# Routed experts in blocks of 128 rows instead of 256

**Trace summary.** The page is one execution under the profiler, slowest core; times in us unless marked ns, Lnnn a source line. Parts: engine busy times, 40 slices in busy tenths (PEclk is TensorE's granted clock), DMA queues, the critical chain, the costliest instruction groups (busy, mean ns, idle before and its releaser), DMA issues.

```text
span 708.6 us, 11212 instructions
## 1 busy us (share of the span) xinstructions
PE 539.1 (76%) x3257; PEld 423.3 (60%) x3258; DVE 338.9 (48%) x1352; ACT 231.3 (33%) x449; POOL 275.2 (39%) x381
## 2 busy tenths in 40 slices
PE   1089999899968848999999977725099999999200
PEld 0067676797636635667598755514089888888200
DVE  3465662154989427466236889502123222232173
ACT  1133433102434413343303433402044444444042
POOL 7200000001675446500001576673135656556493
PEclk9999998556979969999966997955589999999755
DMA  7520000000000131000000000111322222221382
GB/s 279 229 70 1 2 1 0 1 1 0 1 1 16 58 99 42 31 1 1 0 1 1 0 2 1 65 53 53 96 65 82 74 73 74 75 72 47 117 292 92
DMA packets 20639, 38.42 MB, mean 54 GB/s; under 512 B 4464, under 2 KB 10992, under 8 KB 20336
## 3 DMA queue, kind: packets, MB, share of 16 engines
q1 hardware_dynamic: 14832, 26.15, 11.4%
q0 software_dynamic: 4608, 9.58, 4.0%
q10 hardware_dynamic: 1152, 2.10, 0.8%
HBM read 21.88 MB, written 15.93 MB: 53 GB/s over the span
## 4 chain that ended last, share of the span: by engine, by line
PE 59%; DVE 14%; issue 11%; ACT 4%; POOL 4%; DMA 3%; SPq 2%; another core or an unknown queue 1%; POOLq 0%; ACTq 0%; DVEq 0%
PE pF L725 7%; PE pPQ L854 5%; PE pQKV L854 5%; PE pKV L672 4%; DVE MID L1111 3%; PE pF L610 3%; PE pQKV L812 3%; PE pPK L612 3%; PE pPK L610 3%; PE pPK L611 3%; DVE st L1101 2%; PE pF L612 2%; PE pF L611 2%; PE pF L685 2%; PE pPK L662 2%
## 5 line engine op out<-in xcount | busy, mean ns | idle before, releaser
L483 POOL TENSOR_TENSOR ve<-mv,eps 128x4 f32<-128x4 f32 x40 | 8.0, 201 | 271.0 <-DVE mv L1105 270.3
L572 POOL DMA_INDIRECT ys<-MID,PQT x80 | 77.7, 971 | 25.9 <-issue 25.3
L501 POOL DMA_INDIRECT xs<-PL,SLOT x64 | 62.3, 973 | 18.7 <-issue 18.6
L725 PEld LDWEIGHTS pF<-KVB,PQT 128*128 128x128 f32 x256 | 49.3, 299 | 1.5 <-ACT PQT L912 1.5
L725 PE MATMUL pF<-KVB,PQT 128*128 128x36 f32 x256 | 49.2, 374 | 1.0 <-DVE DS L1171 1.0
L1342 DVE TENSOR_SCALAR MID<-pPQ,PQT 128x128 f32<-128x128 f32 x40 | 12.2, 347 | 75.0 <-remote 44.7
L970 ACT ACTIVATE HT<-pPK,wunscale 128x512 f32<-128x512 f32 x32 | 21.1, 687 | 69.3 <-PE pPK L612 64.6
L854 PE MATMUL pPQ<-E,HT 128*128 x320 | 40.5, 280 | 3.6 <-ACT HT L1006 2.3
L812 PE MATMUL pQKV<-E,HT 128*128 128x128 f32 x256 | 36.0, 301 | 8.0 <-issue 4.7
L488 POOL TENSOR_TENSOR rs<-ve,halves 128x4 f32<-128x4 f32 x40 | 40.8, 1019 | 3.1
L854 PEld LDWEIGHTS pPQ<-E,HT 128*128 128x128 f32 x320 | 37.3, 191 | 7.5 <-issue 7.3
(11 more groups left out here) (235 smaller groups left out, 1326.9 us busy)
## 6 DMA issues: line engine op xcount, KB each, us to landing
PQT<-xs SPq DMA_DIRECT2D x40, 132.0 KB
MID<-ys SPq DMA_DIRECT2D x8, 512.0 KB, 4.4
PQT<-in_ew1T SPq DMA_DIRECT2D x1, 2304.0 KB, 10.2
E<-in_ew2T SPq DMA_DIRECT2D x1, 2304.0 KB, 9.6
X<-in_x SPq DMA_DIRECT2D x8, 256.0 KB, 7.2
HT<-in_ew1T SPq DMA_DIRECT2D x8, 256.0 KB, 3.7
sh<-PK SPq DMA_DIRECT2D x8, 256.0 KB, 2.0
PK<-sh SPq DMA_DIRECT2D x8, 256.0 KB, 3.9
```

The costliest lines, as they stand in the source:

```text
L501: eng.indirect_dma_start(xs, bass.IndirectOffsetOnAxis(SLOT[:, g, t, a:a + 1], 0), PL[:, g, t, a, :], None).then_inc(s_scat[g], 16)
L572: eng.indirect_dma_start(ys, bass.IndirectOffsetOnAxis(XS[q][:, t, ID_AT:ID_AT + 1].bitcast(U32), 0), Y[q][:, t, :], None).then_inc(s_ysc[ ...
L725: m = nc.tensor.matmul(pF[t // 2][:, a:a + w], PQT[:, g, c, t * P:(t + 1) * P], KVB[:, c * w:(c + 1) * w], start=True, stop=True)
```

**Starting point.**

| | before |
|---|---|
| median of 3 runs | 704.14 us (702.81 to 711.77) |
| the profiled execution's own time | 710.54 us |
| its span | 708.6 us |
| PE busy | 539.1 us (76%) |
| POOL busy | 275.2 us (39%) |
| DVE busy | 338.9 us (48%) |
| ACT busy | 231.3 us (33%) |
| block loads | 40, 132 KB each |
| result scatters (L572) | 80, 971 ns each |

**Reference program.**

```python
x = x + _layernorm(attention_layer(_layernorm(x)))
# mixture of experts on x_flat = _layernorm(x), T = 4096 tokens, D = 128, HIDDEN = 512
shared = silu(x_flat @ shared_w1.T) @ shared_w2.T
top_k_gates, top_k_idx = jax.lax.top_k(x_flat @ gate_w.T, 2)       # of 8 experts
gates = zeros((T, 8)).at[arange(T)[:, None], top_k_idx].set(softmax(top_k_gates, axis=1))
h = jnp.einsum('td,ehd->teh', x_flat, experts_w1)
expert_out = jnp.einsum('teh,edh->ted', silu(h), experts_w2)
x = x + _layernorm(shared + jnp.einsum('ted,te->td', expert_out, gates))
```

**Modification.** BW falls from 256 to 128. The number of blocks, rounded up to whole rounds of eight, goes from 40 to 72; the rows that they hold go from 10,240 to 9,216. Per block there is one transpose, one bank of four 128-column groups for the up-projection, one SiLU of 512 columns, one gating pass and one scatter, where there were two of each (the up-projection's twelve matmuls per block stay twelve, each half as wide). The banks of the up-projection and the SiLU outputs now form rings of four blocks instead of two. The filler and spare rows are halved too, and the tables of blocks grow with their number.

```diff
-BW = 2 * P
+BW = P
 NBLK = -(-(TOPK * B * S // BW + E - 1) // UNROLL) * UNROLL
...
-                    sp.dma_start(XS[q], xs[bass.ds(row, BW)].rearrange("(p a) w -> p a w", a=2)).then_inc(s_bx[q], 16)
+                    sp.dma_start(XS[q], xs[bass.ds(row, BW)]).then_inc(s_bx[q], 16)
...
-                    for t in range(2):
-                        eng.indirect_dma_start(ys, bass.IndirectOffsetOnAxis(XS[q][:, t, ID_AT:ID_AT + 1].bitcast(U32), 0),
-                                               Y[q][:, t, :], None).then_inc(s_ysc[q], 16)
+                    eng.indirect_dma_start(ys, bass.IndirectOffsetOnAxis(XS[q][:, ID_AT:ID_AT + 1].bitcast(U32), 0),
+                                           Y[q], None).then_inc(s_ysc[q], 16)
...
-                for t in range(2):
-                    m = nc.tensor.transpose(turned[q % 2][:, t * P:(t + 1) * P], XS[q][:, t, 0:D], ident[:])
-                m.then_inc(s_bT, 1)
+                nc.tensor.transpose(turned[q % 2][:, 0:BW], XS[q][:, 0:D], ident[:]).then_inc(s_bT, 1)
...
                 for c in range(EC):
-                    o = banks[q % 2 * 2 + c // 2][:, c % 2 * BW:(c % 2 + 1) * BW]
                     w = [v[:, bass.ds(ew, 1), c * P:(c + 1) * P].rearrange("p e h -> p (e h)") for v in (E1H, E1L)]
-                    m = three(o, w, [XBH[:, q % 2, :], XBL[:, q % 2, :]])
-                    if c % 2:
-                        m.then_inc(s_u, 1)
+                    m = three(banks[q % 4][:, c * BW:(c + 1) * BW], w, [XBH[:, q % 2, :], XBL[:, q % 2, :]])
+                m.then_inc(s_u, 1)
...
-                pe.wait_ge(s_si, 2 * k + 2)
-                h = HT[:, q % 2 * 2:q % 2 * 2 + 2, :].rearrange("p a (c s) -> p (a c) s", s=BW)
-                for t in range(2):
-                    for c in range(EC):
-                        w = E2[:, bass.ds(ew, 1), c, :].rearrange("p e d -> p (e d)")
-                        m = nc.tensor.matmul(outs[q % 2][:, t * P:(t + 1) * P], h[:, c, t * P:(t + 1) * P], w,
-                                             start=(c == 0), stop=(c == EC - 1))
+                pe.wait_ge(s_si, k + 1)
+                for c in range(EC):
+                    w = E2[:, bass.ds(ew, 1), c, :].rearrange("p e d -> p (e d)")
+                    m = nc.tensor.matmul(outs[q % 2][:, 0:D], HT[:, q % 4, c * BW:(c + 1) * BW], w,
+                                         start=(c == 0), stop=(c == EC - 1))
                 m.then_inc(s_do, 1)
...
-                    wait(pe, s_si, 2 * k - 2)
+                    wait(pe, s_si, k - 3)
...
-                    for h in range(2):
-                        if h == 0:
-                            wait(act, s_do, k - 1)
-                        act.wait_ge(s_u, 2 * k + h + 1)
-                        A(HT[:, q % 2 * 2 + h, :], banks[q % 2 * 2 + h][:], ACT.Silu, scale=wunscale[:]).then_inc(s_si, 1)
+                    wait(act, s_do, k - 3)
+                    act.wait_ge(s_u, k + 1)
+                    A(HT[:, q % 4, :], banks[q % 4][:], ACT.Silu, scale=wunscale[:]).then_inc(s_si, 1)
...
-                for t in range(2):
-                    s = v.tensor_scalar(Y[q][:, t, :], (pQKV, pPQ)[q % 2][:, t * P:(t + 1) * P],
-                                        XS[q][:, t, GATE_AT:GATE_AT + 1], None, ALU.mult)
-                s.then_inc(s_y, 1)
+                v.tensor_scalar(Y[q], (pQKV, pPQ)[q % 2][:, 0:D], XS[q][:, GATE_AT:GATE_AT + 1], None,
+                                ALU.mult).then_inc(s_y, 1)
```

More of the change, by code:

```diff
@@ L94, in sem, with parts @@
             return ctx.enter_context(nc.semaphore(name))
+        def parts(flat, *widths):
+            at = 0
+            for w in widths:
+                yield flat[:, at:at + w]
+                at += w
         X = sb("X", [P, NG, GW])
@@ L174, in build @@
         jb = sb("jb", [P, NBLK])
-        IND, INB = (HT[:, i, 0:NBLK * E].rearrange("p (j e) -> p j e", e=E) for i in range(2))
-        GTK = HT[:, 2, 0:E * NK].rearrange("p (e k) -> p e k", e=E)
-        CEM = HT[:, 3, 0:E * E].rearrange("p (a e) -> p a e", a=E)
+        ind, inb, gtk, cem = parts(HT[:].rearrange("p a f -> p (a f)"), NBLK * E, NBLK * E, E * NK, E * E)
+        IND, INB = (v.rearrange("p (j e) -> p j e", e=E) for v in (ind, inb))
+        GTK = gtk.rearrange("p (e k) -> p e k", e=E)
+        CEM = cem.rearrange("p (a e) -> p a e", a=E)
         EJ = sb("EJ", [P, NBLK])
@@ L203, in build @@
         pq = PQT[:].rearrange("p g c f -> p (g c f)")
[L205 to L209, removed]
         EW1, W_f, wqkT_f, omT_s, omBD_f, ones, sel_a, sel_b = parts(
@@ L214, in build @@
         omBD = omBD_f.rearrange("p (h m) -> p h m", h=H)
-        XS = [v.rearrange("p (t w) -> p t w", t=2) for v in parts(pq, *[2 * RW] * UNROLL)]
+        XS = list(parts(pq, *[RW] * UNROLL))
         mid = MID[:].rearrange("p a f -> p (a f)")
-        Y = [v.rearrange("p (t d) -> p t d", t=2) for v in parts(mid, *[2 * D] * UNROLL)]
-        SPR = mid[:, 0:E * 2 * RW].rearrange("p (c w) -> p c w", w=RW)
-        FIL = pq[:, UNROLL * 2 * RW:(UNROLL + E) * 2 * RW].rearrange("p (e a w) -> p e a w", e=E, a=2)
+        Y = list(parts(mid, *[D] * UNROLL))
+        SPR = mid[:, 0:SPARE // P * RW].rearrange("p (c w) -> p c w", w=RW)
+        FIL = pq[:, UNROLL * RW:(UNROLL + E) * RW].rearrange("p (e w) -> p e w", e=E)
         YC = [mid[:, 0:2 * GW], mid[:, 2 * GW:4 * GW]]
@@ L363, in _ @@
                 row = sp.value_load(filslot[0:1, e:e + 1], min_val=0, max_val=XROWS - BW)
-                sp.dma_start(xs[bass.ds(row, BW)].rearrange("(p a) w -> p a w", a=2), FIL[:, e]).then_inc(s_fill, 16)
+                sp.dma_start(xs[bass.ds(row, BW)], FIL[:, e]).then_inc(s_fill, 16)
             sp.wait_ge(s_fill, 16 * E)
@@ L373, in load_blocks @@
                     row = sp.value_load(ROW[0:1, bass.ds(j * UNROLL + q, 1)], min_val=0, max_val=XROWS - BW)
-                    wait(sp, s_ysc[q], j * 32)
-                    sp.dma_start(XS[q], xs[bass.ds(row, BW)].rearrange("(p a) w -> p a w", a=2)).then_inc(s_bx[q], 16)
+                    wait(sp, s_ysc[q], j * 16)
+                    sp.dma_start(XS[q], xs[bass.ds(row, BW)]).then_inc(s_bx[q], 16)
             load_blocks(0)
@@ L382, in _ @@
             for q in range(UNROLL):
-                sp.wait_ge(s_ysc[q], 32 * (NBLK // UNROLL))
+                sp.wait_ge(s_ysc[q], 16 * (NBLK // UNROLL))
             def load_results(i):
@@ L544, in stage @@
                         pool.wait_ge(s_num, 2 * NG)
-                        zero_rows(FIL, 3, [[BW, E], [1, 2]], RESULTS, 2)
+                        zero_rows(FIL, 3, [[BW, E]], RESULTS, 1)
                     if k == 13:
@@ L869, in blocks @@
                     else:
-                        nc.tensor.transpose(turned[(q + 1) % 2][:, 0:P], XS[q][:, 0, 0:D], ident[:])
+                        nc.tensor.transpose(turned[(q + 1) % 2][:, 0:P], XS[q][:, 0:D], ident[:])
                     up_block(j, q, weights_of(j, q))
@@ L990, in hi_block @@
                 k = j * UNROLL + q
-                wait(act, s_u, 2 * k - 2)
+                wait(act, s_u, k - 1)
                 act.wait_ge(s_bT, k + 1)
@@ L1337, in result @@
             def result(j, q):
-                wait(dve, s_ysc[q], j * 32)
+                wait(dve, s_ysc[q], j * 16)
                 dve.wait_ge(s_do, j * UNROLL + q + 1)
-                for t in range(2):
-                    s = v.tensor_scalar(Y[q][:, t, :], (pQKV, pPQ)[q % 2][:, t * P:(t + 1) * P],
-                                        XS[q][:, t, GATE_AT:GATE_AT + 1], None, ALU.mult)
-                s.then_inc(s_y, 1)
+                v.tensor_scalar(Y[q], (pQKV, pPQ)[q % 2][:, 0:D], XS[q][:, GATE_AT:GATE_AT + 1], None,
+                                ALU.mult).then_inc(s_y, 1)
             def blocks(j, last):
```

**Predicted.** The prediction took TensorE to bound the block stage: 2.02 us a block times 72 is 145 us against 143, 2 us lost, with about 3 us gained around the stage; it forecast 704 us, range 688 to 732.

**Outcome.** Slower: a run takes 11.9% more time than it did.

The kernel became slower: 790.63 us against 706.59 us (medians of 10 runs each), a ratio of 1.119 with a 95% interval of 1.115 to 1.124.

The account below looks back on a forecast made before the run.

Parts of the forecast that it names:

- TensorE busy for 19.2 of 20 us: Block stage before the change: TensorE sets the pace at the full granted clock, 3.57 us a block for 40 blocks.
- idle per block I keep at 0.14 us: TensorE in each block: idle time stays 0.14 us, because register reads and waits come once a block.
- The rival of the prediction: Up-projection: 128-column matmuls still start 0.11 us apart, block 2.5 us, kernel about 740 us; slower by over 2% got 0.30.
- 0.065 us to an fp16 matmul of 128 columns: Up-projection on TensorE: twelve half-width matmuls that keep their twelve weight loads, 0.78 us a block.
- 1.88 us to a block's matmuls: TensorE per block: transposes 0.13 us, down-projection 0.97 and up-projection 0.78, without the idle time.
- Around the stage: Outside the block stage: first load, first turn and last scatters half as large, about 3 us gained.

**Why the prediction was wrong.**

The main cause: with blocks of 128 rows TensorE no longer waits for its matmuls but for its own instruction stream. Register loads, address operations, waits and matmul issue take about 3.2 us for a block of 128 rows and hardly more (about 3.3) for one of 256. Before, this ran behind 3.3 us of matmuls and cost little; after, the matmuls take 1.7 us and the stream 3.2 us, 72 times instead of 40. With loads and address operations taken out of the changed kernel, and nothing else (each block then uses a fixed expert's weights), a block took 1.76 us instead of 3.28 and the kernel 692.96 us instead of 790.63.

- **What bounds the kernel.** The prediction read "TensorE busy for 19.2 of 20 us" as bound by matmuls. That was right for blocks of 256 rows, but it hid a second limit of nearly the same size. Its parts, from the steady distances between blocks: four unused loads at constant addresses took 3.11 us a block, two took 1.80, so a load with the two instructions behind it takes (3.11 - 1.80) / 2 = 0.65 us, and 1.80 - 2 x 0.65 = 0.5 us is left for the waits and the issue of seventeen matmuls. The changed kernel with one load a block took 2.55 us and with two 3.20, again 0.65 for a load, and 2.55 - 0.65 - 0.5 = 1.4 us is left for the twelve address operations, by subtraction. Two loads, addresses, waits and issue make 3.2 us. The trace of the changed kernel agrees on the load without any subtraction: from the start of a load to the next instruction after the two behind it are 0.65 us (median), 0.30 of them the load's own record.
- **The same sum for blocks of 256.** Two loads and as many address operations are 2.7 us, and the waits and the issue of 22 matmuls, estimated from the 0.5 us for 17, make it about 3.3, against 3.31 us of matmuls: both limits lay side by side. One more unused load, which should make it 4.0, made it 4.00 us a block. Without loads and addresses a block of 256 took 3.41 us instead of 3.57.
- **The step that failed: "idle per block I keep at 0.14 us".** It took the idle time that was left over after hiding as the cost of the register reads and waits. What the stream added after the change was about 1.5 us a block (3.20 less the 1.73 that it took in steady stretches with constant experts), ten times as much. The register loads could be seen beforehand: the trace of the kernel before has them at `L836 PEldq TENSOR_LOAD <-EW x80: 297/303/489, 513.4 to 656.4; - x80`, two a block. The rival of the prediction, matmuls of 128 columns that still start 0.11 us apart, was another mechanism and did not happen.
- **The matmuls.** The prediction put 0.065 us to an fp16 matmul of 128 columns and 1.88 us to a block's matmuls. Without the stream's gaps they started 0.056 us apart and a block took 1.73 us. So the weight loads were no obstacle. The Trainium skill, page "TensorE: Matmul & The Clock Gate", section "Back-to-back issue gap", gives about 81 ns for a sustained matmul of 128 columns; here it was 56 ns, and the measurement decides.
- **Around the stage.** About 3 us were forecast as a gain from smaller first and last blocks. From the last transpose to the end there were 53.1 us instead of 57.6, so 4.5 us came back there. The start of the stage moved by 18 us between runs of the same code ahead of it and shows nothing.
- **Other explanations that fell.** A wait for another engine: with the experts constant all semaphores and transfers stayed and the gaps went. Latency between a load and the first use of its value: moved a whole block ahead, the load cost the same, 2.70 us a block both times. TensorE's clock: the granted clock was 1.00 from 520 us to the end of the block stage before, and after it was 1.00 from 520 to 680 us and no lower than 0.95 from there to the stage's end, far too little for a stage 94 us longer (up to 520 us it was lower in both).
- **Not settled.** No run took the address operations away alone, so their 1.4 us stay a difference. The trace bears it out in part: from the start of one of the up-projection's eight to the next instruction are 0.10 us (for the high parts of the weights) or 0.06 us (for the low parts). The rest was not divided further; with constant addresses and the loads kept, the next load starts 0.07 us after the first of the same twelve matmuls' weight loads, and with the eight address operations among them 0.96 us pass. Nor was the wider ring of SiLU and up-projection buffers tried by itself, and no run left out the two instructions behind a load, which by the trace are 0.29 of its 0.65 us.

The Trainium skill, page "DMA: Bandwidth & Descriptors", section "Latency and other measured facts", states a floor of about 600 ns for a `tensor_load`. Here the load's own record is 0.30 us (median of 144), and only with the two instructions behind it does it come to 0.65; the measurement decides.

**What to carry to other kernels.**

Before a loop body is cut in half, count what an engine's instruction stream does once per body and not per element: register loads, address operations, waits. If the engine is busy with matmuls all the time, that cost does not show in its busy share or its idle time until the matmuls become shorter than it. Two things show it beforehand: the sequencer's rows, in which the starts of these instructions give what each of them takes, and a run of the kernel before with one more unused load, which shows how much room is left (here little: 0.43 us of the 0.65 came through). Moving a load ahead does not help where the load itself holds the stream; fewer loads do (2.70 us a block instead of 3.28 with one load instead of two), and so do constant addresses where the data allow them.

**What the runs showed of the hardware that was not expected.**

- A register load on TensorE took 0.65 us of its instruction stream with the two instructions that follow it (0.30 us is the record of the load itself), used or unused, right before its use or one block ahead.
- The idle time that it makes is labelled "issue" in the changed kernel, but in the kernel before with an extra load it is put down to ScalarE's SiLU, 13.5 us of it in 100 us.
- Matmuls of fp16 with 128 columns and a new set of weights each started 0.056 us apart when nothing else stood between them.
